# Deferred shared parts taken earlier at the seam of two images, and spectra stored one image at a time

**Profile.** One profiled execution on the slowest core, in us unless ns is written; L12 is line 12 of the kernel. 1 busy time (PEld: TensorE's weight loads), 2 busy tenths in 40 slices (PEclk: granted clock), 3 DMA queues, 4 the chain that ended last, 5 costly groups with the idle time before them and its releaser, 6 DMA issues.

```text
span 4396.4 us, 171388 instructions
## 1 busy us (share of the span) xinstructions
PE 4015.4 (91%) x74524; PEld 3311.6 (75%) x74524; DVE 2989.9 (68%) x5002; ACT 2259.9 (51%) x3954; POOL 791.7 (18%) x1107
## 2 busy tenths in 40 slices
PE   6999784589999999999999999999999999999999
PEld 6999663368686878686868686868686969696857
DVE  7999796467676767676767676757575757575744
ACT  7888584244444444454444444444444444454433
POOL 4444301011111111111111111111111111111111
PEclk8999855689999999999999999999999999999999
DMA  8888512423232324242424141414141414150402
GB/s 280 283 279 283 155 48 59 115 53 100 63 100 60 103 57 106 54 109 50 113 49 115 46 117 46 117 45 118 42 121 38 125 34 129 31 132 24 125 24 69
DMA packets 524340, 441.37 MB, mean 100 GB/s; under 512 B 119009, under 2 KB 521441, under 8 KB 523617
## 3 DMA queue, kind: packets, MB, share of 16 engines
q1 hardware_dynamic: 523680, 431.54, 35.8%
HBM read 288.72 MB, written 142.61 MB: 98 GB/s over the span
## 4 chain that ended last, share of the span: by engine, by line
PE 76%; DVE 3%; ACT 1%; issue 1%; SPq 1%; DMA 1%; POOL 0%; ACTq 0%; POOLq 0%; DVEq 0%
PE bank L1356 49%; PE bank L1308 23%; PE bank L1259 3%; PE bank L1248 1%; DVE x L1799 1%; SPq L1169 1%; DVE s L1775 1%; ACT x L1609 1%; DMA x<-x_in 0%; ACT s L1599 0%; SPq L120 0%; POOL sums L1521 0%; DVE w L1791 0%; DVE n L1703 0%; ACT shared L1621 0%
## 5 line engine op out<-in xcount | busy, mean ns | idle before, releaser
L1356 PE MATMUL bank<-x,w 64*64 64x512 f16 x24192 | 2025.7, 377 | 0.0
L1356 PEld LDWEIGHTS bank<-x,w 64*64 64x64 f16 x24192 | 1222.2, 105 | 154.9 <-issue 0.9
L1356 PE MATMUL bank<-s,w 64*64 64x512 f16 x8832 | 1177.0, 385 | 147.8 <-ACT shared L1621 136.0
L1308 PE MATMUL bank<-n,w 64*64 64x512 f16 x18576 | 1191.6, 376 | 3.6 <-DVE x L1697 3.6
L1259 PE MATMUL bank<-waves_sb,wave 64*64 64x256 f16 x7680 | 1094.5, 270 | 6.2 <-DVE const L1819 6.2
L1308 PEld LDWEIGHTS bank<-n,w 64*64 64x64 f16 x18576 | 769.4, 106 | 249.4 <-issue 9.9
L1259 PEld LDWEIGHTS bank<-waves_sb,wave 64*64 64x64 f16 x7680 | 795.1, 191 | 48.3 <-issue 10.3
L1521 POOL TENSOR_TENSOR sums<-x 128x258 f32<-128x258 f32 x528 | 426.4, 810 | 1808.7 <-DVE s L1775 1808.7
L1356 PEld LDWEIGHTS bank<-s,w 64*64 64x64 f16 x8832 | 544.9, 107 | 224.6 <-issue 171.4
L1570 ACT ACTIVATE n<-x,rstd_b 128x512 f16<-128x512 f32 x512 | 368.5, 720 | 574.2 <-DVE x L1697 573.7
L1718 DVE BATCH_NORM_STATS2 shared<-x 128x6 f32<-128x256 f32 (+1 forms) x832 | 309.4, 414 | 385.0 <-ACT x L1589 381.8
(11 more groups left out here) (184 smaller groups left out, 4158.1 us busy)
## 6 DMA issues: line engine op xcount, KB each, us to landing
x_chunk<-x_in SPq DMA_DIRECT2D x128, 1024.0 KB, 7.6
x<-x_in SPq DMA_DIRECT2D x2048, 64.0 KB, 2.0
y_out<-x SPq DMA_DIRECT2D x1024, 128.0 KB, 2.4
spec_parts<-spectrum_dram SPq DMA_DIRECT2D x64, 128.0 KB
coeff<-coeff_r_in SPq DMA_DIRECT2D x8, 512.0 KB, 3.8
coeff<-coeff_i_in SPq DMA_DIRECT2D x8, 512.0 KB, 4.9
spectrum_dram<-spec SPq DMA_DIRECT2D x16, 256.0 KB, 2.9
spectrum_dram<-diagonal SPq DMA_DIRECT2D x16, 256.0 KB, 3.1
```

Source lines behind the costliest of these rows:

```text
L1308: done = nc.tensor.matmul(bank[BANKS3[s]][halves(j), 0:rows * W], w3[halves(r), wh, a, d, :], n2[halves(r), at:at + rows, xh, d:d + W], st ...
L1356: done = nc.tensor.matmul(bank[on][halves(j), :], w[halves(r), wh, a, t, :], src[halves(r), at:at + 4, xh, k:k + K], start=(r == 0 and fir ...
```

**Old kernel.**

| profile before | |
|---|---|
| time of the profiled execution | 4398.18 us |
| its span | 4396.4 us |
| PE busy | 4015.4 us (91%) |
| PEld busy | 3311.6 us (75%) |
| DVE busy | 2989.9 us (68%) |
| ACT busy | 2259.9 us (51%) |
| POOL busy | 791.7 us (18%) |
| PE L1356 waiting for ACT shared L1621 | 136.0 us in 14 waits, longest 10.0 |
| ACT wave L1563 waiting for PE L1248 | 95.6 us in 14 waits |
| chain that ended last | PE 76%, DVE 3%, ACT 1%, issue 1%, SPq 1% |

**Reference program.**

```python
# x: (16, 32, 256, 256) float32
x = x + spectral_conv(_gn(x))       # layer 0: 16 x 16 modes kept
x = x + spectral_conv(_gn(x))       # layer 1: 32 x 32 modes kept
x = x + conv3x3(_gn(x), W) + b      # layer 2: zero padding
x = x + conv5x5(_gn(x), weight)     # layer 3: reflected padding
# _gn: 16 groups of 2 channels, (v - mean) / sqrt(var + 1e-5) over each group of an image
```

**Modification.** Three parts. (1) At the seam ScalarE takes the two deferred shared parts of the previous image as soon as the early statistics records, which lie in the same buffer, have been aggregated; that is ahead of the square root. ScalarE normalises pair 0 before it makes the high weights, and the third sum comes after them. VectorE normalises pair 0 before the low weights, makes the constant after pair 1, and takes the even parts of the old steps 14 and 15 between the pairs. (2) In the 3x3 stage ScalarE and VectorE take each wave part one step earlier. (3) In the first image's synth stage the spectra of images 1 to 15 are stored one image after each of the loads of steps 3 to 17, in place of three or four images after the loads of steps 5, 9, 13 and 17.

```diff
             for s in range(STEPS):
                 load_x0(0, s)
-                if s % 4 == 1 and 1 <= s // 4 < len(written):
-                    store_spectra(sp, splits(B)[s // 4], spectrum, delta_parts, turned_parts, written[s // 4])
+                if RING <= s < RING + B - 1:
+                    n = s - RING + 1
+                    store_spectra(sp, [n], spectrum, delta_parts, turned_parts,
+                                  written[next(k for k, images in enumerate(splits(B)) if n in images)])
...
# ScalarE, take_x3 (and likewise with g in VectorE's statistics)
-                    if with_next and s % 4 == 3 and s // 4 + 1 < WAVES:
+                    if with_next and s % 4 == 2 and s // 4 + 1 < WAVES:
                         wave_part(b + 1, s // 4 + 1)
...
# ScalarE, conv5
+                if with_prev:
+                    act.wait_ge(stat_step, b * STAT_LINKS + 2)
+                    for s in range(MAIN, STEPS5):
+                        take_shared(b - 1, s, True)
                 act.wait_ge(var3_ready, b + 1)
                 nc.scalar.activation(std3[:], var3[:], ACT.Sqrt, bias=eps[:]).then_inc(std3_ready, 1)
 
                 act.wait_ge(rstd3_ready, b + 1)
-                for n in range(3):
-                    sums3(b, n)
+                act.wait_ge(reflected, b + 1)
+                sums3(b, 0)
+                sums3(b, 1)
+                normalise3(b, 0)
                 act.wait_ge(centre5_ready, b + 1)
                 nc.scalar.activation(changed(0), centre5.rearrange("p t (a m) -> p t a m", a=2), ACT.Copy).then_inc(w5_high, 1)
-                act.wait_ge(reflected, b + 1)
-                for n in range(AHEAD):
+                sums3(b, 2)
+                for n in range(1, AHEAD):
                     if n > 3:
                         sums3(b, n - 1)
                     normalise3(b, n)
                 sums3(b, AHEAD - 1)
                 for _, kind, n, old in due(with_prev, with_next)[0]:
-                    if kind == "shared":
-                        take_shared(b - 1 if old else b, n, old)
+                    if kind == "shared" and not old:
+                        take_shared(b, n, False)
...
# VectorE, weights5
                 sums3(b, 0)
+                normalise3(b, 0)
                 dve.wait_ge(w5_high, b + 1)
...
# VectorE, conv5
                 weights5(b)
                 for n in range(1, 3):
                     sums3(b, n)
-                for n in range(AHEAD - 1):
-                    normalise3(b, n)
-                    if n == 2:
-                        sums3(b, 3)
+                normalise3(b, 1)
                 dve.wait_ge(const_summed, b + 1)
                 nc.vector.tensor_scalar(const4[:], bank[6][:, 0:1], -1.0, None, ALU.mult).then_inc(const4_ready, 1)
+                if with_prev:
+                    take_x4(b - 1, MAIN, EVEN)
+                normalise3(b, 2)
+                normalise3(b, 3)
+                sums3(b, 3)
+                if with_prev:
+                    take_x4(b - 1, MAIN + 1, EVEN)
                 normalise3(b, AHEAD - 1)
                 sums3(b, AHEAD - 1)
                 if with_next:
                     image_rstd(b + 1)
                 for _, kind, n, old in due(with_prev, with_next)[1]:
-                    if kind in ("even", "odd"):
+                    if kind == "odd" or kind == "even" and not old:
                         take_x4(b - 1 if old else b, n, EVEN if kind == "even" else ODD)
```

More of the change, by code:

```diff
@@ L1074, in spatial @@
         UNITS = 3 * STEPS5
+        STAT_LINKS = 7
         BANKS3 = [7, 0, 1, 2, 3, 4, 5] * 4 + [7, 2, 3, 4, 5]
@@ L1664, in _ @@
         def _(dve):
-            STAT_LINKS = 7
             def image_rstd(b):
@@ L1731, in statistics @@
                                 last = nc.vector.bn_stats(records_late[part, late(2 * PER3 + f)], x3[part, SHIFT, of])
-                    if with_next and g % 4 == 3 and g // 4 + 1 < WAVES:
+                    if with_next and g % 4 == 2 and g // 4 + 1 < WAVES:
                         wave_part(b + 1, g // 4 + 1)
```

**After the run.** Change in run time: -2.6%.

The changed kernel took 4285.4 us (median of 4 runs, 4282.84 to 4287.74) against 4400.52 us (4396.42 to 4405.07) for the kernel before on the same chip: a ratio of 0.9739, 95% interval 0.9727 to 0.9751, 2.6% faster. It lies in the predicted range, 11 us under the point forecast. The profiled execution's span is 4285.3 us against 4396.4, so 111.1 us less; the work is the same.

What follows compares the result with a forecast made beforehand. TensorE was taken to bound the image stages, with its one long stop at the seam; 6.7 us times 15 seams, 100 us, and together with the stores some 102 us less gave 4296 us, range 4272 to 4330.

Steps and rivals of the forecast that it cites:

- The wait that the profile names, for the old shared part, hides a second limit right behind it: At the seam TensorE idles 9.97 us for ScalarE's old shared part; with that gone, it still needs the fifth high sum.
- A stop of 3.7 us stays: TensorE at the seam: some 0.4 us lost for the constant, then the fifth sum near 1816.5; 3.7 of 9.97 us stay.
- 6.7 us less in a seam: Each of 15 seams: 6.3 us of stop saved, up to 1.7 us more if the clock stays up; 6.7 taken.
- The earlier wave parts are neutral: Taking wave parts earlier in the 3x3 stage should change nothing, since TensorE has no stop there.
- About 4 us from spreading out the stores: First image's stage, bound by issuing DMAs: stores 0.43 to 0.5 us, not up to 0.88; about 4 us over 30, unsure.
- The way to the other side: ScalarE awaits old step 15 before the square root; if late, 8 us more per seam gives 4418 us; 0.02 for slower.

**Why the prediction was right, and where a step of it missed.**

The main cause of the outcome is the seam between two images. With the reordered seam alone, the wave parts and the stores as before, the kernel took 4319.3 us where the kernel before took 4397.0: 77.7 of the 111 to 115 us. TensorE's stop there fell from 9.7 to 4.1 us on average, 15 times.

- *The wait that the profile names, for the old shared part, hides a second limit right behind it.* Right, and the reason why the sum came near. With the two old shared parts taken early and nothing else, the stop fell by 2.7 us only (32.8 us in all), and the wait passed to the constant. With the chain of normalised pairs shortened (pair 0 ahead of the weights, the constant after pair 1) and the shared parts left behind it, the stop fell by 3.0 us (45.8 us in all). Together they gave 77.7 us.
- *A stop of 3.7 us stays, set by the constant (0.4 us) and then by the fifth high sum.* The two limits were right, the size a little short: 1.1 and 2.95 us in the seam looked at, 4.1 us on average. The constant came 0.7 us later than that; VectorE makes it behind the low weights, two more sums and pair 1. The fifth sum came 0.6 us later than it was put.
- *6.7 us less in a seam, a part of it from the lower clock.* This term was mis-sized: it is 5.0 us between the 3x3 stages of images 1 to 14. The idle time fell by 5.6 us in place of 6.3, and no clock came back. The two stops that stay were still followed by the lower clock, and TensorE then worked at it for 4.0 us on average, against 3.6 before.
- *The earlier wave parts are neutral, as TensorE has no stop there.* This step failed: the absence of a wait in the list was read as the absence of a stop. TensorE lost about 0.25 us to VectorE's copy of each wave part but the first of an image. With that move alone the 3x3 stage went from 74.8 to 73.1 us and the kernel took 17.2 us less. In the changed kernel the same 1.7 us an image stand in full, 24 us in images 1 to 14 and 2 us in the first. This is what made up for the term that was too large.
- *About 4 us from spreading out the stores, of which the sum took 2; the stage is bound by the issuing of DMAs.* The stores' issuing was sized well: 3.2 us less in the changed kernel, 3.7 us with that move alone. What the step put at nothing is the waits of SyncE's loads for a free x buffer: 28.7 us in 17 waits before, 24.6 us in 9 after. The stage became 7.1 us shorter, and the kernel with that move alone took 8.4 us less. In the changed kernel the queue issues without a gap only while stores stand between the loads; during the last 56 loads it waits for buffers, as before.
- *The way to the other side: TensorE ends the old step 15 late and delays the square root.* Did not come: ScalarE ended that part 0.6 us before the square root could start.

That the total came out within 11 us is in part luck. In the profiled executions the seams gave 25 us less than was added up for them, and the wave parts (26 us, put at nothing), the first image's own start of its 5x5 stage (3 us, not counted) and the stores (7 us in place of 2) gave 34 us more.

**What to carry to other kernels.**

Before taking a wait away, list what the waiting instruction and the few behind it need besides, with the times at which each comes: the next of them is what the change can gain at most, and here two changes worth 33 and 46 us alone were both needed for 78. A list of waits shows only gaps that the profile sees; on an engine whose ends are modelled look at the spacing of starts and compare the period of a repeating stretch with its count of instructions. Where one queue issues all DMAs of a stage, mix the kinds evenly rather than in bursts: a burst of stores also holds up the loads behind it. A row that merges DMAs takes in their waits, so look at those apart before the time is put down to issuing.

**What the runs showed of the hardware.**

The seam's price depends on the moment as well as on the length of the stop. With the instructions of each seam the same, the clock came back 2.6 to 6.0 us after TensorE's restart in the kernel before, and 2.7 to 5.9 us with the earlier wave parts alone, with a mean of 3.6 and 4.7. In each of the seven traces of this case, a us of work at the lower clock made seam and 5x5 stage longer by 0.47 to 0.57 us. That is why a gain of 1.7 us an image, all ahead of the seam, arrived as 1.1 us. The Trainium skill, "TensorE: Matmul & The Clock Gate", part 1 on the HAM clock gate, says that one and the same kernel can show different numbers of matmuls at the low clock from run to run; between the seams of one run these traces show a spread of that kind, 2.6 to 6.0 us. That the moment of the restart is what makes the spread was read from the traces and not tried by an experiment.

After the change, 14 of the 15 seams have a stop of 0.9 to 1.2 us and, some 1.2 us of work later, one of 2.9 to 3.2 us; the last has one of 4.5 us. The lower clock followed in all 15, and in 9 of them it fell only 0.8 to 1.2 us after TensorE was back at work. Whether the longer of the two stops would have been enough by itself was not tried.

The issue of a store got dearer with the number in a row: stores of 256 KB took 0.43 and 0.47 us as a pair, about 0.5 us each as third and fourth, and 0.71 to 0.91 us from the fifth of a burst on. The first two loads of 64 KB behind a burst took 0.71 and 0.66 us, behind a pair of stores about 0.5; further loads in a row did not get dearer, most took 0.43 us in both kernels.
